# Tail of a recommender kernel: first-layer sums by halves of the samples, tile order, last layer as a row, and three more uncopied chunks of block 0

## What was changed

- Chunks 12 to 14 of block 0 are gathered from the table as well (`C0` 12 to 15).
- The numeric tile goes second and the pooled tile fourth in the order of tiles; their weights go to a place of their own (`D1m`, in the ids' buffer) and are loaded earlier; `D1e` is loaded earlier too, and by SyncE's queue.
- Each tile's product with D1 is made in two halves of 256 samples, into other banks (one bank holds two output blocks of one half).
- The last tile's gathers are ordered by samples; its transposes, the copy, its cross sums, its first-layer product, and the second layer are done by halves, the first half before the second half's gathers are waited for. The cross sums of the 12 other tiles are reduced before it.
- The last layer has the weights stationary and gives one row of samples, with the cross part added by matmuls against the identity; the final transpose is gone, and VectorE and ScalarE copy half a row each.

```diff
+        deep = lambda h, m: ps[:, BZ1 + 2 * h + m // 2, HALF * (m % 2):HALF * (m % 2) + HALF]
+        deep_2 = lambda h, m: ps[:, DEEP[h], HALF * m:HALF * m + HALF]
...
-        C0 = 12
+        C0 = 15
...
-        ORDER = (0, 1, 2, 3, 4, KNUM, KPOOL, 5, KATT, 6, KMIX, 7, 8)
+        ORDER = (0, KNUM, 1, KPOOL, 2, 3, 4, 5, KATT, 6, KMIX, 7, 8)
...
+            move_scores(2 * Q, False)
+            sp.wait_ge(pl_ok, Q)
+            sp.dma_start(D1e, D1[0:P * KE, :].rearrange("(k p) n -> p k n", p=P)).then_inc(ld_d1e, 16)
+            move_scores(2 * Q + 1, False)
+            sp.wait_ge(oh_ok, PB * 2 * Q)
+            for i, kf in enumerate((KNUM, KPOOL)):
+                sp.dma_start(D1m[:, i, :], D1[P * kf:P * kf + P, :]).then_inc(ld_d1m, 16)
+            with sp.Fori(2 * Q + 2, NBLK) as b:
                 move_scores(b, False)
 
 
             sp.wait_ge(pl_ok, 2 * Q)
-            sp.dma_start(D1l, D1[P * KE:, :].rearrange("(k p) n -> p k n", p=P)).then_inc(ld_late, 16)
+            sp.dma_start(D1l[:, 0:KNUM - KE, :], D1[P * KE:P * KNUM, :].rearrange("(k p) n -> p k n", p=P)).then_inc(ld_late, 16)
+            for kf in (KATT, KMIX):
+                sp.dma_start(D1l[:, kf - KE, :], D1[P * kf:P * kf + P, :]).then_inc(ld_late, 16)
             sp.dma_start(D2s, D2.rearrange("(k p) n -> p k n", p=P)).then_inc(ld_late, 16)
             sp.dma_start(D3s, D3.rearrange("(k p) n -> p k n", p=P)).then_inc(ld_late, 16)
             sp.dma_start(wh2, Wh[FEAT:, :].rearrange("(a n) o -> a (n o)", a=1).to_broadcast([P, H3])).then_inc(ld_late, 16)
-            sp.wait_ge(finT_ok, 1)
-            sp.dma_start(out.rearrange("(q p) -> q p", p=P), finT).then_inc(out_ok, 16)
+            sp.wait_ge(frow_ok, 2)
+            sp.dma_start(out.rearrange("(a n) -> a n", a=1), frow).then_inc(out_ok, 16)
...
-            pool.dma_start(D1e, D1[0:P * KE, :].rearrange("(k p) n -> p k n", p=P)).then_inc(ld_d1e, 16)
-            for f in range(NCAT):
+            def gather_field(f, q, done):
+                t = user_emb if f < NU else item_emb if f < NU + NI else ctx_emb
+                gather(base[:, q, E * f:E * f + E], t.rearrange("f v e -> (f v) e"), cat_x[:, f, q:q + 1], done)
+
+            for f in range(2 * LAST):
                 if f == NU:
                     continue
-                t = user_emb if f < NU else item_emb if f < NU + NI else ctx_emb
                 for q in range(Q):
-                    gather(base[:, q, E * f:E * f + E], t.rearrange("f v e -> (f v) e"), cat_x[:, f, q:q + 1], cats_got[f // 2])
+                    gather_field(f, q, cats_got[f // 2])
+            for q in range(Q):
+                for f in range(2 * LAST, NCAT):
+                    gather_field(f, q, cats_got[LAST] if q < Q // 2 else cats_half)
...
+            half = lambda h: slice(HALF * h, HALF * h + HALF)
+
             def deep1(kf):
                 n = POS[kf]
                 pe.wait_ge(bT_mv, n + 1)
                 if n == 0:
                     pe.wait_ge(ach, 2)
-                w = D1e[:, kf, :] if kf < KE else D1l[:, kf - KE, :]
+                if kf in (KNUM, KPOOL):
+                    pe.wait_ge(ld_d1m, 32)
+                elif kf >= KE:
+                    pe.wait_ge(ld_late, 96)
+                w = D1e[:, kf, :] if kf < KE else D1m[:, (KNUM, KPOOL).index(kf), :] if kf in (KNUM, KPOOL) else D1l[:, kf - KE, :]
                 for m in range(M1):
-                    i = mm(ps[:, m, :], w[:, P * m:P * m + P], baseT[:, kf, :], start=(n == 0), stop=(n == KT - 1))
-                    if n == KT - 1:
-                        i.then_inc(pe_e, 1)
+                    for h in range(2):
+                        mm(deep(h, m), w[:, P * m:P * m + P], baseT[:, kf, half(h)], start=(n == 0 and m % 2 == 0), stop=False)
...
-                cross(kf)
-            base_tile(ORDER[-1])
-            deep1(ORDER[-1])
-            cross(ORDER[-1]).then_inc(x_ok, 1)
-            for m in range(M2):
+                i = cross(kf)
+            i.then_inc(x_ok, 1)
+
+            def last_tile(h):
+                pe.wait_ge(cats_got[LAST] if h == 0 else cats_half, 16 * Q)
+                for q in (2 * h, 2 * h + 1):
+                    i = nc.tensor.transpose(ps[:, BTR, P * q:P * q + P], base[:, q, P * LAST:P * LAST + P], ident[:, :])
+                i.then_inc(bT, 1)
+
+            def deep1_last(h):
+                pe.wait_ge(bT_mv, KT + h)
+                for m in range(M1):
+                    mm(deep(h, m), D1l[:, LAST - KE, P * m:P * m + P], baseT[:, LAST, half(h)],
+                       start=False, stop=(m % 2 == 1)).then_inc(pe_e, 1)
+
+            def deep2(h):
                 for kf in range(M1):
-                    if m == 0:
-                        pe.wait_ge(ach, 2 + kf + 1)
-                    i = mm(ps[:, DEEP[m], :], D2s[:, kf, P * m:P * m + P], g1[:, kf, :], start=(kf == 0), stop=(kf == M1 - 1))
-                i.then_inc(pe_e, 1)
-                if m == 0:
-                    pe.wait_ge(x_mv, 1)
-                    for q in range(Q):
-                        i = mm(ps[:, BWB, 4 * q:4 * q + 4], xrow[:, P * q:P * q + P], xsum[:, :], start=True, stop=True)
-                    i.then_inc(xs_ok, 1)
+                    pe.wait_ge(ach, 2 + (M1 + M2) * h + kf + 1)
+                    for m in range(M2):
+                        i = mm(deep_2(h, m), D2s[:, kf, P * m:P * m + P], g1[:, kf, half(h)],
+                               start=(kf == 0 and m == 0), stop=(kf == M1 - 1 and m == M2 - 1))
+                        if kf == M1 - 1:
+                            i.then_inc(pe_e, 1)
+
+            def head(h):
+                row = ps[0:1, (BTR, BWB)[h], 0:HALF]
+                pe.wait_ge(ach, 2 + (M1 + M2) * h + M1 + 1)
+                mm(row, v3[:, 0:1], g2[:, 0, half(h)], start=True, stop=False)
+                for q in range(2):
+                    mm(row[:, P * q:P * q + P], fin[:, 4, 2 * h + q:2 * h + q + 1], ident[:, :], start=False, stop=False)
+                pe.wait_ge(ach, 2 + (M1 + M2) * h + M1 + M2)
+                mm(row, v3[:, 1:2], g2[:, 1, half(h)], start=False, stop=True).then_inc(pe_e, 1)
+
+            def cross_last(h):
+                pe.wait_ge(bT_mv, KT + h)
+                for q in (2 * h, 2 * h + 1):
+                    i = mm(ps[:, BWB, 4 * q:4 * q + 4], baseT[:, LAST, P * q:P * q + P], xw[:, LAST, 0:4],
+                           start=False, stop=(q == Q - 1))
+                return i
+
+            pe.wait_ge(x_mv, 1)
+            for q in range(Q):
+                mm(ps[:, BWB, 4 * q:4 * q + 4], xrow[:, P * q:P * q + P], xsum[:, :], start=(q == 0), stop=False)
+            last_tile(0)
+            cross_last(0)
+            deep1_last(0)
+            deep2(0)
+            last_tile(1)
+            cross_last(1).then_inc(xs_ok, 1)
+            deep1_last(1)
+            deep2(1)
             pe.wait_ge(v3_ok, M2)
-            pe.wait_ge(ach, 2 + M1 + M2)
-            for q in range(Q):
-                for kf in range(M2):
-                    i = mm(ps[:, BTR, q:q + 1], g2[:, kf, P * q:P * q + P], v3[:, kf:kf + 1], start=(kf == 0), stop=(kf == M2 - 1))
-            i.then_inc(pe_e, 1)
             pe.wait_ge(fin_ok, 1)
-            nc.tensor.transpose(ps[0:Q, BWB, 0:P], fin[:, 11, :], ident[:, :]).then_inc(pe_e, 1)
+            head(0)
+            head(1)
...
-            for n, kf in enumerate(ORDER):
+            for n, kf in enumerate(ORDER[:-1]):
                 act.wait_ge(bT, n + 1)
                 nc.scalar.activation(baseT[:, kf, :], ps[:, DEEP[n % 2], :], ACT.Copy).then_inc(bT_mv, 1)
                 if n == 0:
                     exps(NBLK - 1)
-            for m in range(M1):
-                act.wait_ge(pe_e, 4 + m + 1)
-                nc.scalar.activation(g1[:, m, :], ps[:, m, :], ACT.Relu, bias=vecT[:, R_D1 + m:R_D1 + m + 1]).then_inc(ach, 1)
-            for m in range(M2):
-                act.wait_ge(pe_e, 4 + M1 + m + 1)
-                nc.scalar.activation(g2[:, m, :], ps[:, DEEP[m], :], ACT.Relu, bias=vecT[:, R_D2 + m:R_D2 + m + 1]).then_inc(ach, 1)
+            for h in range(2):
+                c = slice(HALF * h, HALF * h + HALF)
+                act.wait_ge(bT, KT + h)
+                nc.scalar.activation(baseT[:, LAST, c], ps[:, BTR, c], ACT.Copy).then_inc(bT_mv, 1)
+                for m in range(M1):
+                    act.wait_ge(pe_e, 4 + (M1 + M2) * h + m // 2 * 2 + 2)
+                    nc.scalar.activation(g1[:, m, c], deep(h, m), ACT.Relu, bias=vecT[:, R_D1 + m:R_D1 + m + 1]).then_inc(ach, 1)
+                for m in range(M2):
+                    act.wait_ge(pe_e, 4 + (M1 + M2) * h + M1 + M2)
+                    nc.scalar.activation(g2[:, m, c], deep_2(h, m), ACT.Relu,
+                                         bias=vecT[:, R_D2 + m:R_D2 + m + 1]).then_inc(ach, 1)
+            act.wait_ge(pe_e, 4 + 2 * (M1 + M2) + 2)
+            nc.scalar.activation(frow[:, HALF:B], ps[0:1, BWB, 0:HALF], ACT.Copy).then_inc(frow_ok, 1)
...
```

(34 more changed lines are left out.)

## The program it belongs to

```python
target_video = item_g[:, 0]
hist_emb = item_emb[0][hist_ids]                       # 512 x 200 rows of 64
attn_in = concat([q, hist_emb, q - hist_emb, q * hist_emb])
score = _mlp3(attn_in, A1, a1, A2, a2, A3, a3)         # 256 -> 256 -> 128 -> 1
w = masked softmax of score
hist_att = (w[..., None] * hist_emb).sum(1)
author_pool, tag_pool = mean pools of item_emb[1], item_emb[7] rows
base = concat([user_g, item_g, ctx_g,                  # 18 gathered fields: tiles 0 to 8
               u_num, i_num, c_num, hist_att,          # numeric; attention
               author_pool, tag_pool, target_video * hist_att, target_video - hist_att])
for k in range(3):                                     # cross layers
    xw = (xl * cross_w[k]).sum(-1, keepdims=True)
    xl = base * xw + cross_b[k] + xl
deep = _mlp3(base, D1, d1, D2, d2, D3, d3)             # 1664 -> 512 -> 256 -> 256
return (concat([xl, deep]) @ Wh + bh)[..., 0]
```

## Baseline

| what | value |
|---|---|
| median of three runs | 1145.35 us |
| profiled execution, its own time | 1144.84 us |
| span of that execution | 1143.0 us |
| PE (matmul) busy | 1048.8 us, 92% |
| POOL busy | 850.0 us, 74% |
| ACT busy | 755.0 us, 66% |
| DVE busy | 622.0 us, 54% |
| PEld (weight loads) busy | 706.1 us, 62% |
| mean granted TensorE clock | 0.971 |
| chain that ended last | POOL 40%, PE 35%, issue 14%, DMA 6% |

### Its profile

The page is one execution under the profiler, slowest core; times in us unless marked ns, Lnnn a source line. Parts: engine busy times, 40 slices in busy tenths (PEclk is TensorE's granted clock), DMA queues, the critical chain, the costliest instruction groups (busy, mean ns, idle before and its releaser), DMA issues.

```text
span 1143.0 us, 24230 instructions
## 1 busy us (share of the span) xinstructions
PE 1048.8 (92%) x7362; PEld 706.1 (62%) x7362; DVE 622.0 (54%) x1756; ACT 755.0 (66%) x1812; POOL 850.0 (74%) x883
## 2 busy tenths in 40 slices
PE   2349999999999999999999999999999999999798
PEld 1236667666676667666766577656766676657443
DVE  6155664666556663766465545656365646555311
ACT  1468886788658884888577666767478758766111
POOL 7687777777777777777777777777777777777771
PEclk9879999999999999999999899999999999989899
DMA  9851111111111111111111111111111111115631
GB/s 169 82 138 24 27 29 29 44 29 46 29 46 26 45 29 45 29 44 29 28 29 28 29 30 28 29 29 28 31 28 28 29 29 29 28 27 73 133 26 8
DMA packets 52448, 47.57 MB, mean 42 GB/s; under 512 B 19233, under 2 KB 36866, under 8 KB 52178
## 3 DMA queue, kind: packets, MB, share of 16 engines
q0 software_dynamic: 28240, 29.94, 15.4%
q1 hardware_dynamic: 21562, 12.57, 4.3%
q10 hardware_dynamic: 2504, 3.33, 1.0%
HBM read 45.37 MB, written 3.23 MB: 43 GB/s over the span
## 4 chain that ended last, share of the span: by engine, by line
POOL 40%; PE 35%; issue 14%; DMA 6%; ACT 3%; ACTq 1%; DVE 1%; POOLq 0%; SPq 0%; DVEq 0%
POOL emb L415 37%; PE ps L573 12%; PE ps L536 6%; PE ps L548 6%; DMA embT<-in_L_rec_item_emb 5%; PE ps L706 3%; POOL parts L415 3%; PE ps L558 2%; PE ps L582 2%; PE ps L524 2%; PE ps L598 1%; ACT h L853 1%; ACT idT L834 1%; PE ps L757 1%; DMA Wn<-in_L_rec_bc 0%
## 5 line engine op out<-in xcount | busy, mean ns | idle before, releaser
L415 POOL DMA_INDIRECT emb<-spare,istage x776 | 751.7, 969 | 240.8 <-issue 234.8
L573 PE MATMUL ps<-h,A2s 128*128 128x400 f32 x1024 | 410.2, 524 | 7.5 <-ACT h L870 6.4
L853 ACT ACTIVATE h<-ps,qbias 128x200 f32<-128x200 f32 x1024 | 353.7, 433 | 77.6 <-PE ps L536 77.6
L1132 DVE TENSOR_TENSOR oh_lo<-ps,idT 100x1024 bf16<-100x1024 bf16 x256 | 176.4, 689 | 240.2 <-PE ps L548 231.6
L573 PEld LDWEIGHTS ps<-h,A2s 128*128 128x128 f32 x1024 | 180.1, 196 | 106.0 <-issue 23.3
L548 PEld LDWEIGHTS ps<-oh_hi,oh_lo 100*128 100x128 bf16 x2048 | 180.7, 130 | 92.7 <-issue 78.9
L548 PE MATMUL ps<-oh_hi,oh_lo 100*128 100x98 bf16 x2048 | 218.3, 286 | 16.3 <-ACT cnt L863 16.0
L536 PE MATMUL ps<-embT,wq 64*128 64x200 f32 x2048 | 215.9, 349 | 10.3 <-issue 9.3
L870 ACT ACTIVATE h<-ps,vecT 128x400 f32<-128x400 f32 x256 | 153.8, 601 | 85.6 <-PE ps L573 85.5
L536 PEld LDWEIGHTS ps<-embT,wq 64*128 64x128 f32 x2048 | 174.5, 191 | 47.7 <-issue 29.8
L863 ACT ACTIVATE cnt<-ps 128x392 bf16<-128x392 f32 x256 | 129.3, 505 | 59.9 <-PE ps L548 51.7
(11 more groups left out here) (167 smaller groups left out, 501.5 us busy)
## 6 DMA issues: line engine op xcount, KB each, us to landing
emb<-spare,istage POOLq DMA_INDIRECT x776, 2.4
spare<-in_L_rec_item_emb ACTq DMA_DIRECT2D x8, 384.0 KB, 11.8
embT<-in_L_rec_item_emb SPq DMA_DIRECT2D x6, 448.0 KB, 22.1
cnt<-in_L_rec_item_emb SPq DMA_DIRECT2D x6, 448.0 KB
Sc<-srow SPq DMA_DIRECT2D x128, 3.1 KB
parts<-in_L_rec_D SPq DMA_DIRECT2D x1, 2048.0 KB, 11.9
parts<-in_L_rec_D POOLq DMA_DIRECT2D x1, 1280.0 KB, 6.7
parts<-in_L_rec_A SPq DMA_DIRECT2D x2, 256.0 KB, 6.7
```

The costliest lines, as they stand in the source:

```text
L415: pool.indirect_dma_start(out=dst, out_offset=None, in_=table, in_offset=bass.IndirectOffsetOnAxis(ap=idx, axis=0)).then_inc(done, 16)
L573: i = mm(z2, A2s[:, c, :], h1[:, j % 2, c, :], start=(c == 0), stop=(c == HK - 1))
L853: i = nc.scalar.activation(h1[:, j % 2, m, L * h:L * h + L], ps[:, BZ1 + 2 * (j % 2) + h, L * m:L * m + L], ACT.Relu, bias=bias)
L1132: i = v.tensor_tensor(oh[0:LH, j % 2, :, :].rearrange("l v (m d) -> l v m d", d=2), kiota[0:LH, comp, 0:n].rearrange("l (m d) -> l m d", d ...
```

## Expected

The prediction took two engines to share the end: GpSimd, issuing gathers back to back, and TensorE, late in the blocks waiting for gathered rows. Gains of 4.2 plus 3.3 us, 7.5 us, gave 1137.8 us, range 1134.0 to 1142.0.

## Measured

Run time stayed within half a per cent, down by 0.47%.

The kernel with the change takes 1139.63 us (median of six runs, 1138.56 to 1143.45); beside it the kernel before took 1145.95 us. The ratio is 0.9953, 95% interval 0.9934 to 0.9973: faster by 0.3 to 0.7%. The profiled execution is the slowest of the six, 1143.45 us with a span of 1141.6 us, so its distance to the trace of before (1.4 us) is smaller than the change's gain, and stretches of it say more than its end.

A forecast was written before the change was run, and what follows sets the result against it.

The forecast's parts named there:

- 3.3 for TensorE's tail: In the tail, after the gain from GpSimd's gathers: TensorE's stretch to the end was to give a further 3.3 us.
- The wait of GpSimd for the copied table goes: Block 0: six gathers of 1.25 us fill GpSimd's 4.5 us wait; both engines reach the tail about 4.2 us earlier.
- Moving a weight load off GpSimd: In GpSimd's stream: taking a weight load off that engine gives it another 1.2 us or so.
- Filling TensorE's 5.87 us wait and the slow product behind it: In the tail: 8 us of numeric and pooled tile work fills TensorE's idle time; last tile starts 6 to 7 us earlier.
- The ending gains 1 us: Behind the last tile's start: halves hide some evictions, row form shortens the last layer, row copy and reduction stand ahead; 1 us.
- The doubled weight loads stay hidden: First-layer products by halves: weight loads double, but at 0.12 us each against 0.22 for a half product should stay hidden.
- the way to a slower kernel: Half products cost 0.3 us instead of 0.22, 16 per tile, thirteen tiles: 17 us more, 1155 us; chance of slower 0.04.

## Afterwards

### Why the prediction of the time held and two of its terms did not

The main cause of the gain is the three further chunks of block 0 that are gathered from the table itself. GpSimd issues its gathers back to back for the whole kernel, about 1.25 us each, and stopped only once for long, 4.5 us for the copy of the table. With 15 chunks in place of 12 in the old kernel and nothing else the kernel took 1138.84 us, 5.9 us less than the 1144.75 us before (ratio 0.9945, 0.9926 to 0.9964); the whole change with 12 chunks again took 1143.96 us, a ratio to before of 0.9990 (0.9968 to 1.0013), no measurable difference.

- Forecast: 1137.8 us, range 1134 to 1142, faster. Measured: 1139.63 us, a gain of 0.47% or 5.4 us by the ratio, where the sum had 7.5: 4.2 for GpSimd's wait and 3.3 for TensorE's tail. The 3.3 us did not come. That the time still lies within 2 us of the forecast is in part luck: 4.2 us alone would have given about 1141 us, inside the range too, and the chunks may be worth more than 4.2 us.
- The wait of GpSimd for the copied table goes, and TensorE follows, 4.2 us: right in kind. Within the change it is worth 3.3 us (1143.96 against 1140.69), alone 5.9 us, or 4.1 to 8.5 us by the interval; why more alone than within stays open, and the intervals allow one value for both. TensorE starts the first pooling product 9.7 us later than before (201.6 against 191.9 us), and still follows, since it waited for gathered rows in later blocks anyway (10.2 us before, 6.0 after).
- Moving a weight load off GpSimd gives another 1.2 us or so: not shown. It was not tried alone; the old ending with the three chunks, the new order and the moved loads took 1138.37 us, the three chunks alone 1138.84, no measurable difference.
- Filling TensorE's 5.87 us wait and the slow product behind it with the numeric and pooled tiles starts the last tile 6 to 7 us earlier: this step failed. In the two profiles of the changed kernel it starts at 1121.38 and 1119.94 us against 1123.71 before, 2.3 and 3.8 us earlier; with the three chunks alone, and the idle time not filled, it starts at 1116.92, 6.8 us earlier. With the new order and the three chunks but the old ending the kernel took 1138.37 us, no different from the three chunks alone. Nor did the slow products go: in the first profile of the changed kernel two of the tail took 5.41 and 4.95 us. The forecast had seen that the tile of context fields 14 and 15 lands only some 5.4 us earlier, but counted one product of 3.6 us behind it. Two stand behind it in TensorE's queue, that of the mixed tile as well (7.07 us), then the cross sums, 2.78, as before the change; and the reduction of the cross sums, now ahead of the last tile, takes 1.9 us more (from this tile to the last 12.0 us against 10.1). In the old kernel TensorE came to that tile at 1113.60 without waiting, 0.3 us after its last gather had landed (issued at 1109.67, 3.6 us to landing). So the idle time earlier in the tail cost next to nothing, and filling it could not bring the end forward. Leaving one whole product out of the changed kernel (1140.24 us against 1140.69) gained nothing; leaving four gathers out (1135.66 us) gained 3.4 to 5 us.
- The ending gains 1 us: wrong in sign by the traces. From the transposes of the tile of fields 14 and 15 to the end of the span the old ending took 29.4 to 29.5 us in all three traces that have it, the new one 30.5 us at full clock and 32.2 to 32.3 us where the clock drops. With the old ending and the whole-sample products put back the kernel took 1138.37 us against 1140.69, though the two intervals (0.9915 to 0.9958, 0.9945 to 0.9975) overlap. The early start on the first half had nothing to hide: in the change's profile the very last gather was issued at 1115.28 and landed 3.6 us later, 2.5 us before TensorE began the last tile at 1121.38. What is in the 1.1 us: the cross sums of twelve tiles are reduced ahead of the last tile, a wait of 0.81 us for their copy and 1.05 us of matmuls, and TensorE waits 0.47 and 0.98 us for ScalarE's two half copies; the old ending had 0.95 us of such matmuls further on and waits of 0.69, 0.87 and 0.32 us. How these share the 1.1 us was not tried one by one.
- The doubled weight loads stay hidden: right. A product by halves took 3.62 us, as before, so the way to a slower kernel, 0.3 us for each half product instead of 0.22, did not come up.

The Trainium skill, Perfetto Trace Analysis, section Optimizing DMA Performance (What "DMA-bound" means), counts it as a form of DMA-bound when the track of the issuing engine is solid with DMA slices. The change's profile agrees, if the pauses of 0.30 us are counted in: between 120 and 1030 us GpSimd is busy 689.8 us with 723 instructions, nearly all gathers, and those pauses make up the rest, while the DMA share of that stretch is 0.16 (columns: stretch, length, busy, granted clock, DMA share, GB/s).

```profile
120.00:1030.00 910.00, 689.76 (x723) 0.99 0.16 34
```

### What to carry to other kernels

Find the stream that hardly ever waits, and count its pauses: here a pause of 4.5 us in it was worth 3.3 to 5.9 us at the end, although TensorE was 92% busy against that engine's 74%. Before filling idle time, look at the next thing that is waited for; if the engine comes to it just as it lands, the filling only moves the wait. Work cut into halves to start sooner adds handovers (1.1 us here), so see first whether the second half would really have been waited for; here all of it had landed 2.5 us before the first half was begun.

### What the runs showed of the hardware

- The granted clock fell to half in the tail with no wait longer than 0.81 us just ahead. In the change's profile it is 0.92 over the last stretch and 1.00 over the one before, which holds the 0.81 us wait; inside the last stretch, after a wait of 0.47 us, it is 0.50 for a while (columns: stretch, length, busy by engine, granted clock, DMA share, GB/s):

```profile
1116.90:1121.40 4.50, 3.69 (x34) 1.58 (x33) 0.69 (x1) 0.00 (x0) 0.00 (x0) 1.00 0.13 7
1121.40:1141.60 20.20, 16.78 (x78) 12.68 (x77) 2.33 (x11) 6.07 (x15) 0.00 (x0) 0.92 0.00 0
1124.00:1125.40 1.40, 1.40 (x4) 1.09 (x4) 0.00 (x0) 0.82 (x2) 0.00 (x0) 0.50 0.00 0
```

  In the last stretch the product of the last tile's first half took 2.91 us instead of 1.97 and the second layer's 4.41 instead of 3.62. That is 1.7 us, the difference between endings of 32.2 and of 30.5 us. Three of the five traces with the new ending have the drop and two do not. None of the three with the old ending has it, where one wait of 0.69 us stands ahead of the same work. Why some and not others stays open. The Trainium skill, TensorE: Matmul & The Clock Gate, Part 1, has the array at 1.2 or 2.4 GHz depending on how busy it is; the trace agrees, with a granted clock of 0.50, 1.2 GHz, in the slow rows.
- All six traces with 15 chunks of block 0 gathered from the table itself have the first pooling product at 198.9 to 201.9 us, the two with 12 chunks at 191.3 and 191.9. The rows show what was late: slices of the pooling table, by ScalarE's waits for them. In the changed kernel with 12 chunks again the third, fourth and seventh slice are taken up so,

```profile
63.51 0.95 ACT L867 ACTIVATE parts<-embT 128x896 bf16<-128x896 f32 x1 [8.39 <-DMA embT<-in_L_rec_item_emb]
68.89 0.95 ACT L867 ACTIVATE parts<-embT 128x896 bf16<-128x896 f32 x1 [1.46 <-DMA embT<-in_L_rec_item_emb]
...
84.42 0.95 ACT L867 ACTIVATE parts<-embT 128x896 bf16<-128x896 f32 x1 [3.16 <-DMA embT<-in_L_rec_item_emb]
```

  and in the whole change so:

```profile
67.85 0.95 ACT L867 ACTIVATE parts<-embT 128x896 bf16<-128x896 f32 x1 [15.11 <-DMA embT<-in_L_rec_item_emb]
76.92 0.95 ACT L867 ACTIVATE parts<-embT 128x896 bf16<-128x896 f32 x1 [5.15 <-DMA embT<-in_L_rec_item_emb]
...
93.23 0.95 ACT L867 ACTIVATE parts<-embT 128x896 bf16<-128x896 f32 x1 [3.26 <-DMA embT<-in_L_rec_item_emb]
```

  Keeping the gathers going through the pause delays the other queue's loads by 4 to 9 us. That the two compete for the DMA engines is the likely reading, and was not tried by itself. The delay did not reach the end here: with the three chunks alone TensorE then waited 2.5 us for gathered rows between 200 and 1034 us, against 10.2 before, and the kernel was 5.9 us faster.
